# Router of the last group in two parts, and activation-times-up kept in PSUM

**Trace summary.** One profiled execution on the slowest core, in us unless ns is written; L12 is line 12 of the kernel. 1 busy time (PEld: TensorE's weight loads), 2 busy tenths in 40 slices (PEclk: granted clock), 3 DMA queues, 4 the chain that ended last, 5 costly groups with the idle time before them and its releaser, 6 DMA issues.

```text
span 513.7 us, 10068 instructions
## 1 busy us (share of the span) xinstructions
PE 427.3 (83%) x3145; PEld 390.7 (76%) x3145; DVE 267.5 (52%) x805; ACT 215.1 (42%) x556; POOL 166.4 (32%) x153
## 2 busy tenths in 40 slices
PE   2779999999999999999999988319999999989400
PEld 1768889988898988889978877309998988989400
DVE  3761565622766623747414665523566476665532
ACT  2365762436653436634246564102443434444100
POOL 3133051200042100222000547151454167552873
PEclk9979999999999999999999998657999999999855
DMA  7999820000210000013300100237155133312334
GB/s 184 365 367 369 289 89 6 3 1 0 69 49 0 0 0 0 18 31 106 139 1 1 51 3 2 82 89 268 63 186 184 61 138 124 119 53 72 96 102 116
DMA packets 36081, 50.03 MB, mean 97 GB/s; under 512 B 5284, under 2 KB 29189, under 8 KB 35906
## 3 DMA queue, kind: packets, MB, share of 16 engines
q1 hardware_dynamic: 23614, 29.85, 17.5%
q0 software_dynamic: 7824, 15.21, 9.6%
q10 hardware_dynamic: 4612, 4.59, 2.8%
HBM read 29.11 MB, written 20.48 MB: 97 GB/s over the span
## 4 chain that ended last, share of the span: by engine, by line
PE 50%; issue 20%; DVE 10%; ACT 7%; POOL 6%; DMA 4%; SPq 2%; ACTq 1%; DVEq 0%; POOLq 0%
PE bank L903 10%; PE bank L905 9%; PE bank L904 9%; PE bank L989 8%; PE bank L1013 5%; POOL raws L729 5%; PE bank L1000 3%; DVE hid L1474 3%; ACT hTh L872 2%; DMA X<-in_x_dram 2%; PE bank L984 2%; PE bank L1025 1%; ACT gact L867 1%; DVE ysb L1485 1%; ACT Wph L852 1%
## 5 line engine op out<-in xcount | busy, mean ns | idle before, releaser
L651 POOL DMA_INDIRECT Xs<-xn,pos_i x30 | 33.8, 1126 | 125.9 <-DVE pos_i L1283 118.3
L1369 DVE TENSOR_REDUCE rowmax<-bank 114x4 f32<-114x456 f32 (+1 forms) x48 | 27.6, 576 | 57.4 <-PE bank L989 55.4
L813 ACT ACTIVATE PP<-bank,nmax 114x114 f32<-114x114 f32 (+1 forms) x192 | 50.5, 356 | 7.6 <-DVE nmax L1373 7.6
L1479 DVE TENSOR_TENSOR hTl<-hid,hTh 128x384 fp32r<-128x384 f32 x36 | 38.2, 1061 | 21.3 <-ACT hTh L872 21.3
L989 PEld LDWEIGHTS bank<-KT,QT 64*114 64x114 f32 (+1 forms) x384 | 37.8, 165 | 10.7 <-issue 10.7
L989 PE MATMUL bank<-KT,QT 64*114 64x114 f32 (+1 forms) x384 | 45.8, 259 | 0.0
L1013 PE MATMUL bank<-V,PP 114*114 114x65 f32 (+1 forms) x384 | 41.7, 253 | 0.0
L668 POOL TENSOR_TENSOR Wgl<-raws,Wgh 128x1024 fp32r<-128x1024 f32 x8 | 19.2, 2395 | 63.2 <-ACT Wgh L852 58.6
L1013 PEld LDWEIGHTS bank<-V,PP 114*114 114x114 f32 (+1 forms) x384 | 39.4, 173 | 0.0
L872 ACT ACTIVATE hTh<-hid 128x384 fp32r<-128x384 f32 x36 | 18.9, 526 | 47.9 <-DVE hid L1474 47.9
L1474 DVE SCALAR_TENSOR_TENSOR hid<-bank,bcols,gact 128x384 f32<-128x384 f32 x36 | 22.1, 613 | 28.4 <-ACT gact L867 16.4
(11 more groups left out here) (192 smaller groups left out, 1274.1 us busy)
## 6 DMA issues: line engine op xcount, KB each, us to landing
Xs<-zero SPq DMA_DIRECT2D x1, 12288.0 KB, 40.2
X<-in_x_dram SPq DMA_DIRECT2D x24, 144.0 KB
xs<-Xs SPq DMA_DIRECT2D x9, 384.0 KB, 4.5
Xs<-ysb ACTq DMA_DIRECT2D x9, 384.0 KB, 3.5
raws<-in_L_ffn_W_gate_dram POOLq DMA_DIRECT2D x6, 512.0 KB, 5.1
raws<-in_L_ffn_W_up_dram POOLq DMA_DIRECT2D x6, 512.0 KB, 6.0
raws<-in_L_ffn_W_out_dram POOLq DMA_DIRECT2D x6, 512.0 KB, 6.8
QT<-in_L_attn_w_q_dram SPq DMA_DIRECT2D x1, 1024.0 KB, 8.4
```

The source lines that it names most:

```text
L651: pool.indirect_dma_start(out=Xs, out_offset=bass.IndirectOffsetOnAxis(ap=pos_i[0:NS[s], k, s:s + 1], axis=0), in_=xn2[0:NS[s], s, :], in_ ...
L813: ins = act.activation(Pr[0:n, r, h * n:(h + 1) * n], T.bank_of(("S", i))[0:n, h * n:(h + 1) * n], ACT.Exp, bias=nmax[0:n, r, h:h + 1], sc ...
L1369: dve.tensor_reduce(rowmax[0:n, r, :], T.bank_of(use)[0:n, 0:4 * n].rearrange("p (h k) -> p h k", h=4), AX.X, ALU.max).then_inc(s_rm, 1)
L1479: dve.tensor_tensor(hTl[:, m, :], hid[m % 2][:], hTh[:, m, :].bitcast(F32), ALU.subtract).then_inc(s_hTlo, 1)
```

**Timings so far.**

- time, median of 3 runs: 511.72 us (511.43 to 513.33)
- the profiled execution: 515.74 us, span 513.7 us
- TensorE busy, whole span: 427.3 us, 83%
- VectorE / ScalarE / GpSimd busy: 267.5 / 215.1 / 166.4 us
- TensorE busy at 378 to 407 us (experts): 27.73 of 29 us, granted clock 1.00
- TensorE busy at 335 to 341 us: 0 of 6 us, granted clock 0.50
- low parts of weights on GpSimd (L668), `Wgl`, `Wpl` / `Wol`: 2.40 / 2.69 us each, six of each in the expert stage
- last scatter of rows issued / first rows loaded (`xs`): 339.91 / 340.77 us
- `tab` written (end of L1451): 334.64 us
- first expert product / last output product: 347.46 / about 481 us

**Reference program.**

```python
def _L0_ffn_ref(residual, W_router, W_gate, b_gate, W_up, b_up, W_out, b_out):
    ...
    router_logits = jnp.einsum('bsd,de->bse', residual, W_router)
    router_probs = jax.nn.softmax(router_logits, axis=-1)
    top_k_probs, top_k_idx = jax.lax.top_k(router_probs, TOP_K)
    top_k_probs = top_k_probs / (jnp.sum(top_k_probs, -1, keepdims=True) + 1e-08)
    one_hot = jax.nn.one_hot(top_k_idx, E, dtype=residual.dtype)
    expert_weights = jnp.einsum('bsk,bske->bse', top_k_probs, one_hot)
    gate = jax.nn.silu(jnp.einsum('bsd,edm->ebsm', residual, W_gate) + b_gate[:, None, None, :])
    up = jnp.einsum('bsd,edm->ebsm', residual, W_up) + b_up[:, None, None, :]
    hidden = gate * up
    expert_out = jnp.einsum('ebsm,emd->ebsd', hidden, W_out) + b_out[:, None, None, :]
    output = jnp.einsum('bse,ebsd->bsd', expert_weights, expert_out)
    return output
...
h = h + _L0_ffn_ref(_layernorm(h, axis=-1), ...)
```

**Change tried.** Two parts. First, in the last group: the experts of a token are chosen from the largest logits (not from the largest probabilities), in `mark`; sub-blocks 0 and 1 are marked, ranked (`rank_early`) and placed (`place_last`) within the last turn, and their rows are scattered first; sub-block 2 follows with `mark(2, 3, 9)`, `rank_late` and a second `place_last`; the softmax and the weights of the two choices come after `tab`, in `weigh_last`. Second, `hid` has no SBUF buffers any more: it is written over the up product in its PSUM bank, and the next up product for that bank waits for `hTl` (`s_hTlo`) where it waited for `hid`.

```diff
         gact = [sb(f"gact{i}", [P, TILE]) for i in range(2)]
-        hid = [sb(f"hid{i}", [P, TILE]) for i in range(2)]
         nbc = sb("nbc", [P, EXPERTS, MAXNT])
         st8 = sb("st8", [P, EXPERTS, EXPERTS])
-        sb("unused", [P, 176])
+        sb("unused", [P, 944])
         Woh, Wol = (sb(n, [P, EXPERTS, MK * EMB], F32R) for n in ("Woh", "Wol"))
...
         mmb, tpb = bank[0:5], bank[5:8]
+        hid = [b[:, 0:TILE] for b in bank[2:4]]
         s_carrier = sem("s_carrier")
...
             add("route", 2)
+            if not following:
+                for new, old in ((("mark", 0), ("route", 1)), (("rank", 1), ("proj", 2)), (("place", 1), ("ln2", 2))):
+                    steps.insert(steps.index(old) + 1, new)
             return steps
...
                         pool.tensor_tensor(hb, hb, bu[0:NS[i], :], ALU.add).then_inc(s_hb, 1)
-                    if kind == "place":
+                    if kind == "place" and i == 0:
                         scatter(g)
...
             turn(LAST, GROUPS - 1)
-            scatter(GROUPS)
+            for k, s, placed in ((0, 0, 1), (0, 1, 1), (1, 0, 2), (0, 2, 3), (1, 1, 2), (1, 2, 4)):
+                pool.wait_ge(s_placed, placed)
+                pool.indirect_dma_start(
+                    out=Xs, out_offset=bass.IndirectOffsetOnAxis(ap=pos_i[0:NS[s], k, s:s + 1], axis=0),
+                    in_=xn2[0:NS[s], s, :], in_offset=None).then_inc(s_scat[k], 16)
...
                 act.wait_ge(s_hid, 4 * j + m + 3)
-                act.activation(hTh[:, m, :], hid[m % 2][:], ACT.Copy).then_inc(s_hThi, 1)
+                act.activation(hTh[:, m, :], hid[m % 2], ACT.Copy).then_inc(s_hThi, 1)
             def tile(j, e, row):
...
                 return last
+            def rank_early(dst):
+                pe.wait_ge(s_marked, 1)
+                pe.wait_ge(s_carry, GROUPS + 1)
+                n = 2 * EXPERTS
+                pe.matmul(dst[0:BM, 0:n], lower[0:BM, 0:BM], flat(A)[0:BM, 0:n], start=True, stop=False)
+                pe.matmul(dst[0:BM, 0:n].rearrange("p (s e) -> p s e", e=EXPERTS), ones[0:BM, 0:BM],
+                          carry[0:BM].rearrange("p (a e) -> p a e", a=1).broadcast_to([BM, 2, EXPERTS]),
+                          start=False, stop=False)
+                return pe.matmul(dst[0:BM, EXPERTS:n], ones[0:BM, 0:BM], A[0:BM, 0, :], start=False, stop=True)
+            def rank_late(dst):
+                pe.wait_ge(s_marked, 2)
+                pe.matmul(dst[0:BM, 0:EXPERTS], lower[0:BM, 0:BM], A[0:BM, 2, :], start=True, stop=False)
+                pe.matmul(dst[0:BM, 0:EXPERTS], ones[0:BM, 0:BM], carry[0:BM, :], start=False, stop=False)
+                pe.matmul(dst[0:BM, 0:EXPERTS], ones[0:BM, 0:BM], A[0:BM, 0, :], start=False, stop=False)
+                return pe.matmul(dst[0:BM, 0:EXPERTS], ones[0:BM, 0:BM], A[0:BM, 1, :], start=False, stop=True)
             def q_or_k(T, g, use):
...
                         mm_free(pe, T, g, use)
-                        rank(g, T.bank_of(use)).then_inc(s_mm, 1)
+                        (rank_early(T.bank_of(use)) if i else rank(g, T.bank_of(use))).then_inc(s_mm, 1)
                     if kind == "S":
...
             pe.wait_ge(s_mmdve, END["dve"])
-            rank(GROUPS, bank[0]).then_inc(s_mm, 1)
+            rank_late(bank[0]).then_inc(s_mm, 1)
             pe.matmul(bank[1][:, 0:EXPERTS], ones[0:BM, :], carry[0:BM, :], start=True, stop=False)
...
                     pe.wait_ge(s_hThi, 4 * j + m + 3)
-                    pe.wait_ge(s_hTlo, 4 * j + m + 1)
+                    pe.wait_ge(s_hTlo, 4 * j + m + 3)
                     for t in range(3):
...
                     gate_or_up(bank[m % 2], Wgh[k], Wgl[k], m, s_g)
-                    pe.wait_ge(s_hid, 4 * j + m + 1)
+                    pe.wait_ge(s_hTlo, 4 * j + m + 1)
                     gate_or_up(bank[2 + m % 2], Wph[k], Wpl[k], m, s_u)
...
                                                tmp8[:], AX.X, ALU.add))
-            def place(turn, src, final=False):
+            def place(turn, src):
                 done = [turn * PLACE]
...
                     dve.tensor_copy(pos_i[0:BM, k, :], pf).then_inc(s_pos_i, 1)
-                if final:
-                    return
                 for s in range(NSUB):
...
                 step(dve.memset(live[:], 1.0))
+            def mark(a, b, before):
+                n, done = b - a, [before]
+                def step(ins, wait=True):
+                    done[0] += 1
+                    ins.then_inc(s_mark, 1)
+                    if wait:
+                        dve.wait_ge(s_mark, done[0])
+                for s in range(a, b):
+                    step(dve.max(top[:, s, :], LG[:, s, :]), s == b - 1)
+                for s in range(a, b):
+                    step(dve.max_index(tix[:, s, :], top[:, s, :], LG[:, s, :]), s == b - 1)
+                step(dve.tensor_copy(tif[:, a:b, :], tix[:, a:b, 0:2]))
+                step(dve.tensor_tensor(lohi[:, 0, a:b], tif[:, a:b, 0], tif[:, a:b, 1], ALU.min), False)
+                step(dve.tensor_tensor(lohi[:, 1, a:b], tif[:, a:b, 0], tif[:, a:b, 1], ALU.max))
+                for k in range(2):
+                    step(dve.tensor_tensor(hot[:, GROUPS, k, a:b, :], be(iota[:], n), bc3(lohi[:, k, a:b], n),
+                                           ALU.is_equal), k == 1)
+                dve.tensor_tensor(A[:, a:b, :], hot[:, GROUPS, 0, a:b, :], hot[:, GROUPS, 1, a:b, :], ALU.add
+                                  ).then_inc(s_marked, 1)
+            def place_last(a, b, src, before):
+                n, done = b - a, [before]
+                def step(ins):
+                    done[0] += 1
+                    ins.then_inc(s_place, 1)
+                    dve.wait_ge(s_place, done[0])
+                step(dve.tensor_tensor(rk[0:BM, a:b, :], src, be(region[:], n)[0:BM], ALU.add))
+                for k in range(2):
+                    step(dve.tensor_tensor(tmp8[0:BM, a:b, :], hot[0:BM, GROUPS, k, a:b, :], rk[0:BM, a:b, :], ALU.mult))
+                    step(dve.tensor_reduce(posf[0:BM, GROUPS, k, a:b], tmp8[0:BM, a:b, :], AX.X, ALU.add))
+                    dve.tensor_copy(pos_i[0:BM, k, a:b], posf[0:BM, GROUPS, k, a:b]).then_inc(s_placed, 1)
+            def weigh_last():
+                done = [0]
+                def step(ins, wait=True):
+                    done[0] += 1
+                    ins.then_inc(s_wgt, 1)
+                    if wait:
+                        dve.wait_ge(s_wgt, done[0])
+                dve.wait_ge(s_rexp, GROUPS + 1)
+                step(dve.tensor_reduce(sm[:], ex[:], AX.X, ALU.add))
+                step(dve.reciprocal(ri[:], sm[:]))
+                step(dve.tensor_tensor(pr[:], ex[:], bc3(ri[:]), ALU.mult))
+                for s in range(NSUB):
+                    step(dve.max(tpr[:, s, :], pr[:, s, :]), s == NSUB - 1)
+                step(dve.tensor_tensor(sm[:], tpr[:, :, 0], tpr[:, :, 1], ALU.add))
+                step(dve.tensor_scalar(sm[:], sm[:], 1e-8, None, ALU.add))
+                step(dve.reciprocal(ri[:], sm[:]))
+                step(dve.tensor_tensor(pw[:], pr[:], bc3(ri[:]), ALU.mult))
+                for k in range(2):
+                    step(dve.tensor_tensor(tmp8[:], hot[:, GROUPS, k], pw[:], ALU.mult))
+                    step(dve.tensor_reduce(wst[:, GROUPS, k, :], tmp8[:], AX.X, ALU.add))
             def reorder(c):
...
                         choose(g, i)
-                    if kind == "place":
+                    if kind == "mark":
+                        mark(0, 2, 0)
+                    if kind == "place" and i == 1:
+                        mm_full(dve, T, g, ("rank", 1))
+                        dve.wait_ge(s_sent, GROUPS + 1)
+                        place_last(0, 2, T.bank_of(("rank", 1))[0:BM, 0:2 * EXPERTS].rearrange("p (s e) -> p s e", s=2),
+                                   0)
+                        dve.sem_inc(s_mmdve, 1)
+                    if kind == "place" and i == 0:
                         mm_full(dve, T, g, ("rank", 0))
...
             turn(LAST, GROUPS - 1)
-            for part in range(4):
-                choose(GROUPS, part)
+            mark(2, 3, 9)
+            dve.tensor_tensor(sh[:], LG[:], bc3(top[:, :, 0]), ALU.subtract).then_inc(s_sh, 1)
             dve.wait_ge(s_mm, END["mm"] + 1)
-            place(GROUPS, bank[0][0:BM, 0:NSUB * EXPERTS].rearrange("p (s e) -> p s e", s=NSUB), final=True)
-            done = [GROUPS * PLACE + 5]
+            place_last(2, 3, bank[0][0:BM, 0:EXPERTS].rearrange("p (s e) -> p s e", s=1), 5)
+            done = [GROUPS * PLACE]
             def step(ins):
...
             dve.tensor_copy(tab[:, 1, :], nb[:]).then_inc(s_tab, 1)
-            choose(GROUPS, 4)
-            choose(GROUPS, 5)
+            weigh_last()
             dve.tensor_copy(posy_i[0:BM].rearrange("p g k s -> p (g k s)"),
...
                 dve.wait_ge(s_silu, 4 * j + m + 3)
```

(11 more changed lines are left out.)

**Effect.** The edit saved 1.6% of the run time.

| | before | after |
|---|---|---|
| time, median | 512.53 us (4 runs, 511.43 to 513.52) | 504.30 us (4 runs, 503.61 to 505.15) |
| ratio | | 0.9841, 95% interval 0.9808 to 0.9873 |
| span of the profiled execution | 513.7 us | 501.5 us |
| last logits written (start) to first expert product | 327.04 to 347.46: 20.42 us | 324.80 to 342.71: 17.91 us |
| expert stage: first gate product to end of last output product | 347.46 to 480.90: 133.44 us | 342.71 to 469.23: 126.52 us |

The kernel is 8.2 us faster. The two spans differ by 12.2 us.

The account below looks back on a forecast made before the run. It took the dependent chain between attention and experts, and TensorE's waits in the nearly unbroken expert stage, as what matters: 511.7 - 1.6 - 6.0 = 504.1 us. It predicted 504.2 us, range 501.3 to 508.3 us.

Parts of the forecast that it names:

- 7.3 us of TensorE's waits: Expert stage: TensorE waits 5.2 us for hid and 2.1 us for hTl over six contended tiles, to be won.
- some 2 us around these stops: Expert stage: about 2 us more lost around TensorE's stops for hid and hTl, beyond the 7.3 us of waits.
- 0.5 us in each of six tiles: Expert stage: up's new wait for hTl two steps back costs 0.5 us per contended tile, 3.3 us given back.
- none in the other tiles: Expert stage: in tiles without contention the new wait of up for hTl has a microsecond to spare.
- forecast 6.0: Expert stage: net gain of 6.0 us, waits and losses around stops won, less the new wait for hTl.
- The slower outcome that was named: Expert stage: longer hold of the up bank exposed in all 36 steps at 0.54 us, 19.4 us, giving 522 us; slower 0.04.
- 2.0 us from the choice without softmax: Gap, last logits to rank product: one sub-block searched without softmax, 1.5 us in place of 3.5, 2.0 us less.
- 0.3 us for work put ahead: Last turn: marks and places of the first two sub-blocks may push the last residual sum and logits back 0.3 us.
- put down as 1.6: Gap between attention and experts: net gain of 1.6 us from the new router.
- the early scatters would have no effect: Gap between attention and experts: scatters start some 6 us sooner and do not bind.

**Why the prediction held, and where its terms were off.**

**The main cause.** The change made the kernel 8.2 us faster (512.53 to 504.30 us, ratio 0.9841 with 0.9808 to 0.9873), and most of it is `hid` in PSUM: that part alone took 506.6 us beside 514.1 us before (ratio 0.9854), and the router part alone 512.0 us (ratio 0.9957). `hTl` is a subtraction on VectorE (what rounding took from `hid`). With both operands in SBUF it took 0.56 us in 24 tile steps and 2.60 or 1.53 us in the 12 during which GpSimd, also reading two SBUF operands, split the weights of a later expert. Rows of the kernel before show that it does not run slowly but stands still:

```profile
368.55 2.40 POOL L668 TENSOR_TENSOR Wpl<-raws,Wph 128x1024 fp32r<-128x1024 f32 x1
...
368.75 2.60 DVE L1479 TENSOR_TENSOR hTl<-hid,hTh 128x384 fp32r<-128x384 f32 x1 [0.59 <-ACT hTh L872]
...
370.91 2.68 POOL L668 TENSOR_TENSOR Wol<-raws,Woh 128x1024 fp32r<-128x1024 f32 x1
...
372.48 1.53 DVE L1479 TENSOR_TENSOR hTl<-hid,hTh 128x384 fp32r<-128x384 f32 x1 [0.59 <-ACT hTh L872]
```

The `hTl` that the profile gives as 368.75 to 371.35 us ended 0.40 us after `Wpl` ended at 370.95, and the next, 372.48 to 374.01, ended 0.42 us after `Wol` ended at 373.59, although one began 2.20 us and the other 1.11 us ahead of GpSimd's end; in its turn `Wol` took 2.68 us where `Wpl` took 2.40. With one operand in PSUM `hTl` takes 0.56 us 36 times, beside the same GpSimd work, and `Wol` takes 2.40 us. With `hid` in SBUF and GpSimd's subtractions replaced by memsets (the low parts of six experts' weights left out) it also takes 0.56 us 36 times, so PSUM is not faster by itself. The Trainium skill, SBUF — State Buffer, section "Who interferes with whom", states that a VectorE instruction with two SBUF inputs contends with a GpSimd instruction that reads SBUF; the traces agree, 2.60 against 0.56 us. The same sentence of the Trainium skill says that a GpSimd instruction that only writes does not contend. The run with memsets does not speak against it but shows little of it, since a memset took 0.95 us and overlapped an `hTl` by 0.2 us only.

**The waits behind it.** The forecast was that the long `hTl` cost 7.3 us of TensorE's waits for `hid` and `hTl` in six tiles, and some 2 us around these stops; the rows named for the 2 us show only the waits. Right in kind, small in size: with `hid` in SBUF, the old wait and no GpSimd subtractions, the expert stage took 122.5 us against 133.3 us with them, so 10.8 us hung on it, not 9.3. Of these, 7.5 us are the waits, and 3.3 us are TensorE's busy time, 125.8 against 122.5 us for the same 810 products. That is the term that was taken as 2. Rows of the kernel before show where it comes from:

```profile
370.71 0.34 PE L905 MATMUL bank<-bTh,Wgl 128*128 128x384 f32 x1
...
371.94 0.45 PE L903 MATMUL bank<-bTh,Wph 128*128 128x384 f32 x1 [0.89 <-DVE hid L1474]
...
372.22 0.34 PE L904 MATMUL bank<-bTl,Wph 128*128 128x384 f32 x1
```

In an unbroken row of these products one starts every 0.17 us and overlaps the one before. Here 1.51 us pass over two starts where 0.34 would, so the stop costs 1.17 us while the profile calls 0.89 of them a wait. The 0.28 us more, over the twelve stops (six for `hid`, six for `hTl`), are an estimate of 3.4 us from these rows, beside the 3.3 measured.

**What the new wait gives back.** The up product now waits until `hTl` of two steps before has read the bank. The forecast was 0.5 us in each of six tiles, put down as 3.3 us where six times 0.5 is 3.0, and none in the other tiles. With GpSimd's reads taken away the stage is 126.15 us with `hid` in PSUM and 122.52 us in SBUF: 3.6 us, of which 2.2 are waits and 1.4 are again busy time (123.9 against 122.5 us). The wait occurs six times, in the tiles in which ScalarE first converts two weights (360.12 to 362.14 us in one of them) and so starts its first SiLU late. Net, the stage went from 133.44 to 126.52 us, 6.9 us less; forecast 6.0. Both terms were a little small, 9.3 for 10.8 and 3.3 for 3.6, and their difference came out 0.9 us short. (The 0.3 us between 10.8 less 3.6 and 6.9 are no more than equal stages differ: with `hid` in PSUM five kernels have 125.9 to 126.8 us.) The slower outcome that was named, 0.54 us in all 36 steps, had the right mechanism in the wrong number of steps: `hTl` was ready in 30 of them.

**The router.** The forecast was 2.0 us from the choice without softmax, less 0.3 us for work put ahead, which is 1.7 and was put down as 1.6. From the last logits to the marks the trace has 1.47 us where it had 3.31, 1.84 us less. The 0.3 us did not come: marking of the first sub-blocks ended at 320.96 us and the residual sum began at 321.01, 1.87 us after the logits of sub-block 1, as before (1.92). The step that missed is that the early scatters would have no effect. They do not hold the load back, but they used to run beside it: the first load of expert rows took 3.74 us of the chain beside the last scatter, and takes 3.15 us now; with the scatters held back and nothing else changed it took 3.73 us. So the gap shrank by 2.5 us (20.42 to 17.91) and not by 1.6. Choosing from logits without working in parts left 18.97 us: 1.5 us come from the missing softmax, 1.0 from the parts. Neither part of the change touches the longest piece of the gap: from `tab` written to the issue of the first load, with eight values read into SyncE's registers one after the other, it is 6.1 us before (334.64 to 340.77) and 6.2 us after (330.43 to 336.61).

**The sum.** 504.2 us were forecast (the sum gave 504.1), 504.3 measured. That this is so close is partly luck: the gain in the gap was taken 0.9 us too small and that in the expert stage 0.9 us too small as well, while the stages of the two traces give 2.5 + 6.9 = 9.4 us where the times give 8.2 (6.5 to 9.8 by the interval), and all runs of the kernel before reached from 511.4 to 516.9 us. The terms are known from the traces to some tenths of a microsecond, the total is not.

**What to carry to other kernels.**

Where a VectorE group has a mean far above its shortest instruction, look at its minimum and maximum and at what GpSimd does beside it: the lost time shows as the length of the instruction and not as a wait. If both operands lie in SBUF, writing one of them to a PSUM bank that is held anyway removes the contention; count what the longer hold of the bank costs in the steps in which the reader comes late, here a third of what was won (3.6 of 10.8 us). When the waits of TensorE are added up, count the stops as well, here 0.28 us each beyond the wait that the profile shows. A chain at a stage boundary is worth ordering by what its next step needs: the choice of experts needs the logits and not the softmax, and a scatter that is done early also shortens the load that follows it.

**What the runs showed of the hardware.**

- A VectorE instruction and a GpSimd instruction, each reading two SBUF operands, did not share but took turns: 2.60 and 1.53 us for 0.56 us of work, and 0.29 us more on GpSimd's side (2.69 against 2.40 us).
- A VectorE instruction with a single SBUF tensor as input (and two columns of scalars) and an SBUF result was held as well. In the kernel after, the second of these rows stands beside GpSimd's `Wol` from 314.52 to 316.89 us, the first beside nothing on GpSimd:

```profile
301.37 0.40 DVE L1512 TENSOR_SCALAR xn<-H,mv,rstd 114x256 f32<-114x256 f32 x1
...
314.76 2.28 DVE L1512 TENSOR_SCALAR xn<-H,mv,rstd 114x256 f32<-114x256 f32 x1
```

  2.28 us against 0.40 for the same operation of the same shape. The change leaves this one as it was (2.28 us before too). The Trainium skill, SBUF — State Buffer, section "Who interferes with whom", names `tensor_scalar` among the VectorE operations that can enter a mode with two ports and then contend with GpSimd; the row agrees, and no run here varied it.
- A load of 384 KB issued 0.86 us after the last scatter of rows took 3.74 us, and 3.15 us when it was issued 4.97 us after it. With the scatters alone held back, so that it came 0.84 us after the last one, it took 3.73 us.
- ScalarE read `hid` from PSUM in 0.492 us and from SBUF in 0.526; VectorE wrote it to PSUM in 0.625 us and to SBUF in 0.613. Neither mattered.
